# Expert tiles whose token rows are transposed by the loading DMA

### What is the reference?

```python
xn = layernorm(x)                                    # x: 8 x 1024 x 256, fp32
mixed_q = xn @ Wq + bq;  mixed_k = xn @ Wk + bk      # additive attention, 16 heads
pooled_q = softmax(score(mixed_q)) weighted sum; pooled_k likewise of mixed_k * pooled_q
s = (pooled_k * mixed_q) @ Wt + bt + mixed_q
top_vals, top_idx = top_k(xn @ router_w, 2)          # 8 experts, 2 per token
imp = softmax(top_vals)
y = sum over the two experts of imp * (silu(xn @ w1[e]) * (xn @ w3[e])) @ w2[e]   # 256 -> 512 -> 256
out = x + s * silu(y)
```

### What was edited?

The table's rows grow from 516 to 640 fp16 values (1280 bytes). The scatter sends 1280 bytes of its staging buffer for each row, the last 248 of them whatever follows in the buffer; for the last row of a buffer these are zeros. A tile is now loaded by a transposing DMA straight into `XG`, the layout that `gate_up` reads; a second DMA brings the four metadata values of each row. TensorE's transposes, their PSUM area and ScalarE's copy are gone. The load of tile t waits until `gate_up(t-2)` has read the buffer; inside the loop it waits for `down(t-3)`, which comes next behind it. The load of tile 2 is issued later than before, and LayerNorm's statistics move to another buffer.

```diff
@@ -83,12 +83,15 @@
     NCH = 3 * E
     LOADS = 2 + 1 + 2 * KC + 2 + 2 * GB
     FAR = -3.0e38
-    RAW = 6224
+    RAW = 6284
     CREDIT = 2
     LB = 2
     TQ = 4
     assert TPB == 2 * TQ
-    ROW = 2 * D + 4
+    META = 2 * D
+    PITCH = META + 4
+    ROW = 5 * P
+    assert ROW >= PITCH and ROW * 2 % 256 == 0
     SHARES = ((1, 3), (4, 4), (2, 3), (4, 3))
     SPLITS, at = [], 0
@@ -211,18 +214,18 @@
         zrow = view(RA, 4 * BW - SUB * ROW // 2, [SUB, ROW], fp16)
         o = 4 * BW
-        SCW = BT * ROW // 2
-        SC = [view(RA, o + q * SCW, [BT, ROW], fp16) for q in range(2)]
-        stats = [view(RA, o + 2 * SCW + 32 * q, [BT, 6]) for q in range(2)]
-        meanvar = [view(RA, o + 2 * SCW + 32 * q + 24, [BT, 2]) for q in range(2)]
-        assert o + 2 * SCW + 64 <= RAW
+        SCW = ((BT - 1) * PITCH + ROW) // 2
+        SC = [view(RA, o + q * SCW, [BT, PITCH], fp16) for q in range(2)]
+        SCrow = [[view(RA, o + q * SCW + u * PITCH // 2, [ROW], fp16) for u in range(BT)] for q in range(2)]
+        assert PITCH % 4 == 0
+        stats = [view(AT, 6 * D - 64 + 32 * q, [BT, 6]) for q in range(2)]
+        meanvar = [view(AT, 6 * D - 64 + 32 * q + 24, [BT, 2]) for q in range(2)]
+        assert o + 2 * SCW <= RAW and 9 * EJ <= 6 * D - 64
         assert SUB == 2
-        GXf = [view(XX, q * ROW, [SUB, ROW], fp16) for q in range(2)]
-        GX = [[GXf[q][:, s, 0:2 * D].rearrange("p (c k n) -> p c k n", c=2, k=KC) for s in range(SUB)]
-              for q in range(2)]
-        XG = [view(XX, 2 * ROW + q * 2 * TS, [2, KC, TS], fp16) for q in range(2)]
-        o = 2 * ROW + 4 * TS
+        GM = [view(XX, q * 8, [SUB, 4], fp16) for q in range(2)]
+        XG = [view(XX, 2 * PITCH + q * 2 * TS, [2, KC, TS], fp16) for q in range(2)]
+        o = 2 * PITCH + 4 * TS
         SG = view(XX, o, [FC, TS])
         HH = [view(XX, o + (1 + q) * FC * TS, [2, FC, TS], fp16) for q in range(2)]
         oy = o + 3 * FC * TS
@@ -279,7 +282,6 @@
         psRank = [PS[:, n, 0:EJ] for n in bank]
         psCnt = [PS[:, n, EJ:2 * EJ] for n in bank]
         psGU = [PS[:, f, :].rearrange("p (m t) -> p m t", m=2) for f in range(FC)]
-        psXG = PS[:, 4:6, :].bitcast(fp16).rearrange("p b (c t) -> p b c t", t=TS)
         psY = PS[:, 6:8, :].rearrange("p b (s d) -> p b s d", d=D)
         psNorm = [PS[:, 4 + q, :] for q in range(2)]
         psAtt = [PS[:, q, 0:D] for q in range(TQ)]
@@ -337,8 +339,7 @@
         s_zero = sem("zeros_stored")
         s_col = sem("index_column_ready")
         s_rows = [sem(f"tile_rows_loaded{q}") for q in range(2)]
-        s_xgt = sem("tile_rows_transposed")
-        s_xg = sem("tile_transpose_copied")
+        s_meta = [sem(f"tile_meta_loaded{q}") for q in range(2)]
         s_gu = sem("gate_up_done")
         s_sg = sem("silu_ready")
         s_h = sem("hidden_ready")
@@ -512,14 +513,18 @@
             def load_tile(t, q, first=False):
                 row = row_of(t)
                 if not first:
-                    sp.wait_ge(s_xgt, t - 1)
                     sp.wait_ge(s_idx, t - 1)
-                sp.dma_start(GXf[q], sorted_dram[ds(row, TS), :].rearrange("(s p) d -> p s d", p=P)
-                             ).then_inc(s_rows[q], 16)
+                    if isinstance(t, int):
+                        sp.wait_ge(s_gu, t * 2 - 2)
+                    else:
+                        sp.wait_ge(s_y, t - 1)
+                sp.dma_start_transpose(XG[q].rearrange("p c k t -> p (c k) t"), sorted_dram[ds(row, TS), 0:META]
+                                       ).then_inc(s_rows[q], 16)
+                sp.dma_start(GM[q], sorted_dram[ds(row, TS), META:META + 4].rearrange("(s p) d -> p s d", p=P)
+                             ).then_inc(s_meta[q], 16)
             load_tile(0, 0, True)
             load_tile(1, 1, True)
-            load_tile(2, 0)
             sp.wait_ge(s_be8, 1)
             sp.dma_start(be_dram[:, :], be8[0:B, :]).then_inc(s_best, 16)
@@ -528,6 +533,7 @@
             sp.wait_ge(s_pooled, 2 * NG)
             sp.wait_ge(s_we, B)
             sp.wait_ge(s_wlo, 2 * NCH)
+            load_tile(2, 0)
             def load_tiles(at, turns):
                 with sp.Fori(0, turns) as i:
@@ -599,6 +605,8 @@
             g.memset(identf[:, :], 0.0)
             g.memset(onesb[:, :], 1.0)
             g.memset(notfirst[:, :], 1.0)
+            for q in range(2):
+                g.memset(SCrow[q][BT - 1][:, PITCH:ROW], 0.0)
             ch(g.iota(jtemp, pattern=[[1, NT], [0, 1]], base=0, channel_multiplier=0))
             ch(g.tensor_copy(meta[:, :, 0:1], jtemp))
             ch(g.iota(jtemp, pattern=[[0, NT], [0, 1]], base=0, channel_multiplier=1))
@@ -623,6 +631,7 @@
             pool.sem_inc(s_xsfree, CREDIT)
             for s in (s_nm, s_nx, s_yb, s_yfree, s_yc):
                 pool.sem_inc(s, CREDIT)
+            pool.sem_inc(s_y, 1)
             pool.sem_inc(s_o, TQ)
             pool.sem_inc(s_ofree, 2 * TQ)
@@ -632,14 +641,14 @@
                 pool.wait_ge(s_scl[q], i * 16 + 16)
                 pool.sem_inc(s_turn, 1)
                 cols = gcol[:, q * BT:(q + 1) * BT, :]
-                g.tensor_copy(SC[q][:, :, 2 * D:ROW], meta[:, ds(k * BT, BT), :])
+                g.tensor_copy(SC[q][:, :, META:PITCH], meta[:, ds(k * BT, BT), :])
                 g.tensor_copy(cols, rowidx[:, ds(k * BT, BT), :]).then_inc(s_col, 1)
                 pool.wait_ge(s_col, k + 1)
                 pool.sem_inc(s_turn, 1)
                 for u in range(BT):
                     for c in range(2):
                         pool.indirect_dma_start(
-                            out=sorted_dram, in_=SC[q][:, u, :], in_offset=None,
+                            out=sorted_dram, in_=SCrow[q][u], in_offset=None,
                             out_offset=bass.IndirectOffsetOnAxis(ap=gcol[:, q * BT + u, c:c + 1], axis=0)
                         ).then_inc(s_sct[q], 16)
@@ -820,11 +829,6 @@
             act.preload_act_table(ACT.Silu)
-            def copy_rows(t, q):
-                act.wait_ge(s_xgt, t + 1)
-                a.copy(XG[q].rearrange("p c k t -> p (c k t)"), psXG[:, q, :, :].rearrange("p c t -> p (c t)")
-                       ).then_inc(s_xg, 1)
-
             def silu_hi(t, q):
                 for h in range(2):
@@ -839,22 +843,18 @@
             def copy_out(t, q):
-                act.wait_ge(s_y, t + 1)
+                act.wait_ge(s_y, t + 2)
                 act.wait_ge(s_yfree, t + 1)
                 a.activation(YB[q].rearrange("p s d -> p (s d)"), psY[:, q, :, :].rearrange("p s d -> p (s d)"),
                              ACT.Copy, scale=sc[:, 7:8]).then_inc(s_yb, 1)
-            copy_rows(0, 0)
-            copy_rows(1, 1)
             silu_hi(0, 0)
             with act.Fori(0, (NS - 3) // 2) as i:
                 for q in range(2):
                     t = i * 2 + 1 + q
-                    copy_rows(t + 1, q)
                     silu_hi(t, 1 - q)
                     copy_out(t - 1, q)
             t = NS - 2
-            copy_rows(t + 1, 0)
             silu_hi(t, 1)
             copy_out(t - 1, 0)
             silu_hi(t + 1, 0)
@@ -1220,9 +1220,9 @@
             def result_rows(t, q, nth):
-                of = GXf[q][:, :, 2 * D:ROW]
+                of = GM[q]
                 expert = iotaT[:, t:t + 1] if isinstance(t, int) else iotaT[:, ds(t, 1)]
-                dve.wait_ge(s_rows[q], nth * 16 + 16)
+                dve.wait_ge(s_meta[q], nth * 16 + 16)
                 dve.wait_ge(s_yc, t + 1)
                 ch(v.tensor_scalar(idxf[:, q, :], of[:, :, 2], expert, float(NT), ALU.is_equal, ALU.mult))
                 ch(v.tensor_tensor(idxf[:, q, :], idxf[:, q, :], of[:, :, 0], ALU.add))
@@ -1441,17 +1441,9 @@
                 src = woff[0:1, t:t + 1] if isinstance(t, int) else woff[0:1, ds(t, 1)]
                 return pe.value_load(src, min_val=0, max_val=WMAX)
-            def transposes(t, q, nth):
+            def gate_up(t, q, nth):
+                w = offset(t)
                 pe.wait_ge(s_rows[q], nth * 16 + 16)
-                for s in range(SUB):
-                    for c in range(2 * KC):
-                        last = t_.transpose(psXG[:, q, c, s * P:(s + 1) * P], GX[q][s][:, c // KC, c % KC, :],
-                                            identh[:, :])
-                last.then_inc(s_xgt, 1)
-
-            def gate_up(t, q):
-                w = offset(t)
-                pe.wait_ge(s_xg, t + 1)
                 for h in range(2):
                     if not (isinstance(t, int) and t == 0):
                         pe.wait_ge(s_h, t * 2 + (h - 1))
@@ -1482,8 +1474,6 @@
             for b in range(2, B - 2):
                 fold(b)
-            transposes(0, 0, 0)
-            transposes(1, 1, 0)
             fold(B - 2)
             fold(B - 1)
@@ -1495,18 +1485,16 @@
             pe.wait_ge(s_wlo, 2 * NCH)
             pe.wait_ge(s_we, B)
             pe.wait_ge(s_be8, 1)
-            gate_up(0, 0)
```

(9 more changed lines are left out.)

### Where does the old version spend its time?

How to read it: one execution, slowest core, us unless ns; L and a number is a source line. 1 busy time by engine, 2 the same in 40 slices (tenths; PEclk the granted TensorE clock), 3 DMA queues, 4 the chain that set the end, 5 groups by cost and what they waited for, 6 DMA issues and landing times.

```text
span 1032.4 us, 24408 instructions
## 1 busy us (share of the span) xinstructions
PE 839.9 (81%) x7095; PEld 713.2 (69%) x7101; DVE 520.6 (50%) x1308; ACT 465.3 (45%) x718; POOL 346.6 (34%) x462
## 2 busy tenths in 40 slices
PE   1686632876457999999999999999999999956566
PEld 1564222863146999999999999999999999944443
DVE  4865756847742344343343344443344344427778
ACT  3773432443402544544444544554444454424444
POOL 1000676657760222222222222222222222225445
PEclk9656765557678999999999999999999999988999
DMA  9956238846672222222232222222322222439996
GB/s 325 311 180 224 90 132 264 272 144 211 211 212 81 65 82 61 82 61 82 65 92 68 82 61 82 61 82 61 83 69 71 62 61 61 133 111 325 378 377 224
DMA packets 123164, 147.01 MB, mean 142 GB/s; under 512 B 11176, under 2 KB 110272, under 8 KB 123008
## 3 DMA queue, kind: packets, MB, share of 16 engines
q1 hardware_dynamic: 101600, 98.56, 31.7%
q0 software_dynamic: 12960, 35.54, 9.2%
q10 hardware_dynamic: 8576, 12.58, 3.6%
HBM read 83.57 MB, written 63.07 MB: 142 GB/s over the span
## 4 chain that ended last, share of the span: by engine, by line
PE 62%; POOL 11%; DMA 8%; issue 8%; DVE 5%; SPq 3%; ACT 1%; ACTq 1%; POOLq 0%; DVEq 0%
PE PS L1464 36%; PE PS L1478 18%; POOL sorted_dram L641 9%; PE PS L1448 3%; DMA xn_both_ways<-xt_dram 3%; PE PS L1375 2%; DMA xn_both_ways<-_attn_hidden_states_dram 2%; DMA sorted_dram<-work,gcol 1%; DMA xn_both_ways<-y_dram 1%; PE PS L1353 1%; PE PS L1365 1%; DMA work<-xs_dram 1%; POOL xn_both_ways L680 1%; DVE xn_both_ways L1260 1%; PE PS L1521 1%
## 5 line engine op out<-in xcount | busy, mean ns | idle before, releaser
L1464 PE MATMUL PS<-xn_both_ways,weights 128*128 128x256 f16 x3408 | 383.6, 273 | 1.6 <-issue 1.6
L1464 PEld LDWEIGHTS PS<-xn_both_ways,weights 128*128 x3408 | 330.5, 98 | 39.1 <-issue 2.1
L1213 DVE SCALAR_TENSOR_TENSOR xn_both_ways<-PS,sc,xn_both_ways 128x512 f32<-128x512 f32 x142 | 106.6, 751 | 273.0 <-ACT xn_both_ways L834 273.0
L834 ACT ACTIVATE xn_both_ways<-PS,sc 128x512 f32<-128x512 f32 x142 | 97.6, 687 | 249.3 <-PE PS L1464 249.2
L1478 PE MATMUL PS<-weights,xn_both_ways 128*128 x1704 | 197.7, 273 | 0.4 <-DVE xn_both_ways L1218 0.4
L1478 PEld LDWEIGHTS PS<-weights,xn_both_ways 128*128 128x128 f16 x1704 | 166.6, 98 | 20.1 <-issue 0.7
L661 POOL DMA_INDIRECT y_dram<-xn_both_ways,gcol x142 | 136.8, 963 | 86.1 <-POOL gcol L657 60.2
L641 POOL DMA_INDIRECT sorted_dram<-work,gcol x128 | 131.0, 1024 | 49.3 <-issue 35.4
L657 POOL CAST gcol<-idxf 128x2 uint32<-128x2 f32 x71 | 13.1, 184 | 375.8 <-ACT xn_both_ways L844 372.0
L1218 DVE TENSOR_TENSOR xn_both_ways<-xn_both_ways 128x512 f16<-128x512 f32 x142 | 97.5, 686 | 6.2
L838 ACT CAST xn_both_ways<-xn_both_ways 128x512 f16<-128x512 f32 x142 | 87.1, 613 | 22.2 <-DVE xn_both_ways L1213 22.2
(11 more groups left out here) (219 smaller groups left out, 773.7 us busy)
## 6 DMA issues: line engine op xcount, KB each, us to landing
xn_both_ways<-sorted_dram SPq DMA_DIRECT2D x71, 258.0 KB, 3.0
xn_both_ways<-y_dram SPq DMA_DIRECT2D x64, 256.0 KB, 5.0
weights<-in_L_ffn_w_dram ACTq DMA_DIRECT2D x24, 512.0 KB, 6.7
xn_both_ways<-_attn_hidden_states_dram SPq DMA_DIRECT2D x16, 512.0 KB, 6.0
xs_dram<-work SPq DMA_DIRECT2D x16, 512.0 KB, 4.6
work<-xs_dram SPq DMA_DIRECT2D x16, 512.0 KB, 4.3
xt_dram<-xn_both_ways SPq DMA_DIRECT2D x8, 1024.0 KB, 8.7
out_dram<-xn_both_ways SPq DMA_DIRECT2D x32, 256.0 KB, 5.3
```

The costliest lines, as they stand in the source:

```text
L834: a.activation(SG[:, 2 * h:2 * h + 2, :], PS[:, 2 * h:2 * h + 2, 0:TS], ACT.Silu, scale=sc[:, 2:3]).then_inc(s_sg, 1)
L1213: v.scalar_tensor_tensor(SG[:, 2 * h:2 * h + 2, :], PS[:, 2 * h:2 * h + 2, TS:2 * TS], sc[:, 6:7], SG[:, 2 * h:2 * h + 2, :], ALU.mult, AL ...
L1464: last = t_.matmul(psGU[f][:, m, :], WR[:, ds(w + at, P)], XG[q][:, xl, kc, :], start=n == 0, stop=n == 3 * KC - 1)
```

### What were the times without the change?

| what | value |
|---|---|
| median of 3 runs | 1039.85 us (1038.62 to 1040.07) |
| span of the profiled execution | 1032.4 us |
| TensorE matmul busy | 839.9 us (81%) |
| VectorE busy | 520.6 us (50%) |
| ScalarE busy | 465.3 us (45%) |
| GpSimd busy | 346.6 us (34%) |
| chain that ended last: TensorE, GpSimd, DMA | 62%, 11%, 8% of the span |
| DMA moved | 147.01 MB, mean 142 GB/s |
| granted TensorE clock, mean of the core | 0.886 |
| granted TensorE clock, 440 to 900 us | 1.00 |

### Did it help?

New time over old: 0.9634, so faster.

The changed kernel takes 1001.13 us (median of 4 runs, 996.01 to 1002.26) against 1039.96 us (median of 4 runs of the kernel before); the ratio is 0.9634 with a 95% interval of 0.9599 to 0.9669, so it is 38.8 us or 3.7% faster.

What follows compares the result with a forecast made beforehand. The prediction took the kernel, where the change acts, to be bound by TensorE's own work. From 1040 us it took 32 for transposes and 6 for the start, added 3 for wider rows: about 1005 us, range 998 to 1045 us.

Steps and rivals of the forecast that it cites:

- The saving per tile: In the expert tiles, removing TensorE's eight transposes cuts the period from 8.31 to 7.86 us, 32 us over 71 tiles.
- The transposed load: Tile load issued at a down stage's end, needed two stages later: lands in 3 to 6 us, hidden behind 7.86 us.
- The start: Before the first gate_up, the two folds of 5.22 us run while the load is under way, saving about 6 us.
- The wider rows: In the scatter and zero stores, rows of 1280 bytes instead of 1032 cost 2 to 3 us, as GpSimd's issue paces.
- The way to a slower kernel: In the tile loop, a late transposed load: landing after 12 us gives a 9.24 us period and about 1100 us.

### Why was the prediction right, and where its sizes were off?

The main cause is TensorE's own time. It was busy without a gap through the expert tiles, and eight transposes took 0.45 us of each tile's 8.31 us period; without them the period is 7.86 us. With those transposes put back into the changed kernel, reading resident weights and followed by no copy, it takes 1030.88 us instead of 1001.13 us, and the period is 8.31 us again. Of the 38.8 us gained, that is about 30, give or take 5; the other 8 us are the earlier start of the expert part.

**The saving per tile was forecast as 71 x 0.45 = 32 us.** The mechanism held. Its size is 30.8 us, as 69 of the 71 groups of transposes lay inside the stage and the first two ahead of it.

**The transposed load was forecast to land in 3 to 6 us and to be hidden behind 7.86 us of work.** It lands in 3.3 us, and TensorE waited for it once, 2.3 us at the first tile. When every load was issued one stage later, in full view of TensorE, it took 3.2 to 3.9 us from issue to landing. The Trainium skill, "VectorE: DVE Perf Modes", section "The three transpose paths", gives 1309 ns for one 128 x 128 transpose by DMA; a tile holds eight, which one after another would be an estimated 10.5 us. The whole load takes 3.3 us here, so here that figure can't be added up block by block.

**The start was forecast to gain 6 us.** The reason given, the last folds no longer standing behind the load, was right. From the load's issue to the first `gate_up` 13.0 us became 3.45 us, a gain of 9.55 us, of which 1.66 us went back into matmuls at a lower clock: 7.9 us net. The 6 us held little beside the folds' 5.22 us. Off this path went also the second load's issue (1.19 us), the transposes of tile 1 (1.03 us) and what followed the folds (a small product, a VectorE operation and their handover, 2.5 us), against some 0.4 us more of landing and handover. The clock's 1.66 us stood in no term. With TensorE made to wait for the rows ahead of those folds the kernel takes 1009.17 us, 8.0 us more, give or take 5.

**The wider rows were forecast to cost 2 to 3 us.** This term was mis-sized: the kernel before with the wide rows alone takes 0.9992 of its time (0.9972 to 1.0013), so between 2.9 us less and 1.3 us more. GpSimd's work on a scatter takes 0.96 us at either width, and the scatters and the gaps between GpSimd's instructions make up two thirds of the chain of waits from 100 to 312 us; the DMA engines' mean busy share there rose only from 0.58 to 0.61. The later last scatter in the profile of the changed kernel (313.01 against 307.39 us) is for the most part no price of the wider rows: four of its 5.6 us were there before the first scatter, whose start varied from 108.5 to 113.0 us among five profiles with wide rows, whatever else they changed.

So the sum of 1005 us was 4 us high: the start's gain was set 1.9 us too low, the rows 3 us too dear, and the transposes' gain 1.2 us too high. That the errors partly cancel, and add up this closely, is in part luck: the rows' cost is known to some 2 us only.

**The way to a slower kernel was a late load: with L from issue to landing, two tiles of work (15.72 us) and L were to make three periods, so that the period passes 8.31 us beyond L = 9.2 us.** The landing time never came near it, so this touched no term of the sum, but the count was wrong. In the loop a tile's load is issued right behind the `down` that follows the `gate_up` two tiles earlier, so one tile of work (7.86 us) and L make two periods. By this estimate, which no run tested with so late a load, 8.31 us are passed beyond L = 8.8 us, and L = 12 us gives 9.93 us instead of 9.24 us, some 1150 us instead of 1100 us. The reckoning also held work and wait alone. In the kernel with each load issued one stage later (1365.21 us, one run) they come to 7.86 + 3.74 = 11.6 us, and the period measured 13.4 us, as the matmuls behind most waits ran at a lower clock. The Trainium skill, "DMA: Bandwidth & Descriptors", section "Rules for kernel authors", advises to issue a DMA early and wait on its semaphore late. This case agrees: the same loads issued one stage later cost 364 us.

### What carries over to other kernels?

Where an engine is busy without a gap, work taken off it is worth its full duration each time, if what replaces it lands before it is needed: compare the landing time with the work between the buffer's release and its next use (here 3.3 against 7.86 us), and issue the load at that release. Look also at what stood in order behind the removed work. Here two folds that needed nothing from the load waited for it, and letting them go first gave another 8 us. A transfer can grow in bytes at no cost that shows, here at most 1.3 us for 24% more bytes a row, while the engine that issues it sets the pace.

### What did the runs show of the hardware?

- A repeated wait costs TensorE more than its length. In the kernel with late loads, with 3.74 us of idleness ahead of `gate_up`, the granted clock stood at 0.59 of 2.4 GHz in the 3.6 us behind it, a mix of the levels 1.2 and 2.4 GHz, and the 48 matmuls took 7.08 us instead of the 5.41 us that they take from a standing start at full clock. This followed 59 of the 68 waits; nine others, 3.6 to 3.7 us long, cost nothing more. Single pauses before the first `gate_up` differ too: behind 3.53 us (the kernel with the transposes put back) its 48 matmuls took 8.01 us, behind 2.34 us (the changed kernel) the clock was 0.63 from 319.6 to 323.4 us and 1.66 us were lost, and behind 1.55 us (the kernel whose last folds wait for the rows) the clock stayed at 1.00 and nothing was lost. The Trainium skill, "TensorE: Matmul & The Clock Gate", section "Part 1: The HAM clock gate", has the clock-gated array at 1.2 GHz when cold and 2.4 GHz when warm, and the trace agrees: in the changed kernel the granted clock is 0.50 from 322 to 324 us and 1.00 from 324 to 326 us.
- A transposing load of 256 rows of 1 KB takes SyncE's queue 1.25 us to issue, against 0.40 us for the plain load, and lands in 3.3 us where TensorE waits for it, against 3.0 us for the plain one. Packets went from 123164 to 198140 over the kernel, and the time of their packets on SyncE's queue from 31.7% to 34.2% of 16 engines' span.
- Repeated runs of the kernel before spread from 1034.27 to 1043.33 us (16 runs), wider than the first three, 1038.62 to 1040.07 us. In the six profiles the time at which the first scatter starts differs by up to 4.7 us (108.3 to 113.0 us), ahead of the first wide row.
